# Attention in a fused kernel: the second head's matmuls one slot behind the first's, exponentials per head, no loops

### Which function is being tuned?

```python
q = to_tokens(_conv1x1(fmap, wq, gain_in))      # (8, 4096, 64), k and v likewise
AA = jnp.sum(q * q, axis=-1)
qk = jnp.einsum('bid,bjd->bij', q, k)
sim = -(AA[:, :, None] + AA[:, None, :] - 2.0 * qk) * scale
attn = jax.nn.softmax(sim, axis=-1)
out = jnp.einsum('bij,bjd->bid', attn, v)
...
x = x + _L0_conv_ref(_gn(x), L0_conv_wq, L0_conv_wk, L0_conv_wv, L0_conv_wo)
x = x + _L1_conv_ref(_gn(x), L1_conv_inhibition_filter)
```

### Which lines change?

In a step TensorE now has 20 slots of two matmuls, five per block. The first head has its four score matmuls at places 0 to 3 and its maximum matmul at place 4; the second head has its maximum at place 0 and its scores at places 1 to 4. Each maximum asks for one ring bank, where a pair asked for two, and the banks go to the second head first. Semaphores for scores and probabilities count heads, not blocks, and ScalarE takes one exponential of 512 columns per head and block. The loops over tiles on the three engines become straight code, and waits for a count of zero or less are dropped. The products with v, the GpSimd additions and the loads keep their order; their waits have the new counts. The core of the diff:

```diff
-TURN_BEFORE = 9
+TURN_BEFORE = 10
-MAXIMA_BEFORE = (4, 8, 12)
...
         def use_of(c, s, h):
-            u = 8 * ((c - 1) % NCH) + 2 * s + h
+            u = 8 * ((c - 1) % NCH) + 2 * s + 1 - h
             return u + (u >= DEN_USE) + (u + 1 >= TURN_USE)
 
         def taken_through(tile, c, s, h):
 
-            return UNITS * (tile - 1) + 8 * c + 2 * s + h + 1
+            return UNITS * (tile - 1) + 8 * c + 2 * s + 1 - h + 1
 
         @block.sync
...
-            def maximum_pair(tile, slot, c, s, start):
-
-                if s == 0:
+            def maximum_ahead(tile, slot, c, s, h, start):
+
+                if s == 0 and h == 1:
                     ahead = tile + 1 if c else tile + 2
                     if c == 0:
-                        pe.wait_ge(qm_loaded[slot], 16 * QM_DMAS * (ahead // 2 + 1))
-                    pe.wait_ge(km_loaded[c], 16 * KM_DMAS * (ahead // NCH + 1))
-                for h in range(2):
-                    bank_free(tile, use_of(c, s, h), start)
-                for h in range(2):
-                    maximum(slot, c, s, h, ring[:, use_of(c, s, h) % RING, :]).then_inc(max_ready, 1)
+                        wait(pe, qm_loaded[slot], 16 * QM_DMAS * (ahead // 2 + 1))
+                    wait(pe, km_loaded[c], 16 * KM_DMAS * (ahead // NCH + 1))
+                bank_free(tile, use_of(c, s, h), start)
+                maximum(slot, c, s, h, ring[:, use_of(c, s, h) % RING, :]).then_inc(max_ready, 1)
 
...
-            def score(tile, slot, jt, term, start):
+            def score(tile, slot, jt, h, term, start):
                 if term == 0 and not (start and jt < 2):
-                    pe.wait_ge(probs_ready, JT * tile + jt - 1)
+                    wait(pe, probs_ready, 2 * (JT * tile + jt - 2) + h + 1)
                 if term == 3 and jt == 0:
-                    pe.wait_ge(r_loaded[slot], 32 * (tile // 2 + 1))
+                    wait(pe, r_loaded[slot], 32 * (tile // 2 + 1))
                 keys = slice(jt * P, (jt + 1) * P)
-                for h in range(2):
-                    rows = slice(h * D, (h + 1) * D)
-                    weight = k_ext[rows, keys] if term == 3 else k_hl[rows, term % 2, keys]
-                    moving = q_ext[rows, slot, :] if term == 3 else q_hl[rows, slot, term // 2, :]
-                    last = nc.tensor.matmul(scores[:, jt % 2, h, :], weight, moving,
-                                            start=(term == 0), stop=(term == 3))
+                rows = slice(h * D, (h + 1) * D)
+                weight = k_ext[rows, keys] if term == 3 else k_hl[rows, term % 2, keys]
+                moving = q_ext[rows, slot, :] if term == 3 else q_hl[rows, slot, term // 2, :]
+                last = nc.tensor.matmul(scores[:, jt % 2, h, :], weight, moving,
+                                        start=(term == 0), stop=(term == 3))
                 if term == 3:
                     last.then_inc(scores_ready, 1)
 
             def times_v(tile, jt):
-                pe.wait_ge(probs_ready, JT * tile + jt + 1)
+                wait(pe, probs_ready, 2 * (JT * tile + jt + 1))
                 for h in range(2):
                     last = nc.tensor.matmul(out_ps[h * D:(h + 1) * D, :], v_sb[:, jt, h * D:(h + 1) * D],
                                             probs[:, jt % PSLOTS, h, :], start=(jt == 0), stop=(jt == JT - 1))
                 last.then_inc(probs_used, 1)
 
...
+
+                    for i in range(5 * STEP):
                         if step == STEPS - 1 and i == TURN_BEFORE and ahead:
                             turn_maxima(tile + 1, chunk_ahead=(ahead == 2))
-                        if maxima and i in MAXIMA_BEFORE:
-                            maximum_pair(tile, 1 - slot if chunk else slot, chunk, MAXIMA_BEFORE.index(i), start)
-                        score(tile, slot, STEP * step + i // 4, i % 4, start)
-                    if maxima:
-                        maximum_pair(tile, 1 - slot if chunk else slot, chunk, 3, start)
+                        for h in range(2):
+                            b, place = divmod(i, 5)
+                            taking = place == (0 if h else 4)
+                            if not taking:
+                                score(tile, slot, STEP * step + b, h, place - h, start)
+                            elif maxima:
+                                maximum_ahead(tile, 1 - slot if chunk else slot, chunk, b, h, start)
 
                     if step == 0 and not start:
                         for jt in range(JT - STEP, JT):
                             times_v(tile - 1, jt)
                     if step == 1 and not start:
...
-                for h in range(2):
+                for h in (1, 0):
                     bank_free(-1, use_of(0, s, h), True)
-                for h in range(2):
+                for h in (1, 0):
                     maximum(1, 0, s, h, ring[:, use_of(0, s, h) % RING, :]).then_inc(max_ready, 1)
-            attend(0, 0, start=True)
-            attend(1, 1)
-            attend(2, 0)
-            with pe.Fori(0, (TILES - 6) // 2, 1) as k:
-                attend(2 * k + 3, 1)
-                attend(2 * k + 4, 0)
-            attend(TILES - 3, 1)
-            attend(TILES - 2, 0, ahead=1)
-            attend(TILES - 1, 1, ahead=0)
+            for tile in range(TILES):
+                attend(tile, tile % 2, start=(tile == 0), ahead=min(2, TILES - 1 - tile))
             for jt in range(JT - STEP, JT):
                 times_v(TILES - 1, jt)
...
-            def exponentials(tile, jt, start):
-                act.wait_ge(scores_ready, JT * tile + jt + 1)
-                if not (start and jt < PSLOTS):
-
-                    act.wait_ge(probs_used, JT * tile + jt - PSLOTS + 1)
+            def exponentials(tile, jt, h, start):
+                wait(act, scores_ready, 2 * (JT * tile + jt) + h + 1)
+                if h == 0 and not (start and jt < PSLOTS):
+
+                    wait(act, probs_used, JT * tile + jt - PSLOTS + 1)
                     before = tile if jt >= PSLOTS else tile - 1
                     j = (jt - PSLOTS) % JT
                     if j in POOL_JTS:
-                        act.wait_ge(pool_added, POOL_OPS * before + pool_ops_through(j))
+                        wait(act, pool_added, POOL_OPS * before + pool_ops_through(j))
                     else:
-                        act.wait_ge(dma_added, 16 * (len(DMA_JTS) * before + DMA_JTS.index(j) + 1))
-                nc.scalar.activation(probs[:, jt % PSLOTS, :, :], scores[:, jt % 2, :, :], ACT.Exp,
+                        wait(act, dma_added, 16 * (len(DMA_JTS) * before + DMA_JTS.index(j) + 1))
+                nc.scalar.activation(probs[:, jt % PSLOTS, h, :], scores[:, jt % 2, h, :], ACT.Exp,
                                      scale=0.25).then_inc(probs_ready, 1)
 
...
-                    exponentials(tile, jt, start)
+                    for h in range(2):
+                        exponentials(tile, jt, h, start)
                     if jt == STEP and not start:
                         copy_out(tile - 1)
                     if jt == 3 * STEP - 1 and not start:
                         copy_denominators(tile - 1)
 
-            attend(0, start=True)
-            attend(1)
-            with act.Fori(0, TILES - 2, 1) as k:
-                attend(k + 2)
+            for tile in range(TILES):
+                attend(tile, start=(tile == 0))
             copy_out(TILES - 1)
             copy_denominators(TILES - 1)
 
...
             def maxima(ahead, c, blocks=range(4)):
 
                 for s in blocks:
-                    for h in range(2):
+                    for h in (1, 0):
                         taken = taken_through(ahead, c, s, h)
-                        dve.wait_ge(max_ready, taken)
+                        wait(dve, max_ready, taken)
                         if c == 0 and s == 0:
-                            dve.wait_ge(max_turned, ahead)
+                            wait(dve, max_turned, ahead)
                         else:
-                            dve.wait_ge(max_read, taken - 2)
+                            wait(dve, max_read, taken - 2)
                         maximum(c, s, h, ring[:, use_of(c, s, h) % RING, :]).then_inc(max_read, 1)
...
             maxima(1, 0, range(0, 2))
             copy_maxima(0, (0, 0))
             maxima(1, 0, range(2, 4))
-            attend(0, 0, start=True)
-            attend(0, 1)
-            attend(1, 0)
-            with dve.Fori(0, (TILES - 6) // 2, 1) as k:
-                attend(k + 1, 1)
-                attend(k + 2, 0)
-            attend(TILES // 2 - 2, 1)
-            attend(TILES // 2 - 1, 0, ahead=1)
-            attend(TILES // 2 - 1, 1, ahead=0)
+            for tile in range(TILES):
+                attend(tile // 2, tile % 2, start=(tile == 0), ahead=min(2, TILES - 1 - tile))
             sum_denominators(TILES - 1, 1)
             for part in range(2):
```

(103 more changed lines are left out.)

8 lines of the change are left out of this document (4 added, 4 removed).

### What did one profiled run look like?

The page is one execution under the profiler, slowest core; times in us unless marked ns, Lnnn a source line. Parts: engine busy times, 40 slices in busy tenths (PEclk is TensorE's granted clock), DMA queues, the critical chain, the costliest instruction groups (busy, mean ns, idle before and its releaser), DMA issues. The chain is left out here.

```text
span 2936.6 us, 50822 instructions
## 1 busy us (share of the span) xinstructions
PE 2796.1 (95%) x16420; PEld 1553.3 (53%) x16420; DVE 1872.1 (64%) x2601; ACT 1248.1 (43%) x1378; POOL 1907.6 (65%) x1085
## 2 busy tenths in 40 slices
PE   4999689999999999999999999999999999999797
PEld 3888445555455555454555454545554545555385
DVE  6332576666676666666666666666666666674267
ACT  2444134444444444444444444444444444444313
POOL 1111257777777777777777777777777777777503
PEclk9999789999999999999999999999999999999898
DMA  5444634444466644444556444445664444444543
GB/s 215 152 155 154 194 81 93 101 101 101 98 125 146 146 100 102 96 101 102 123 137 156 98 101 100 101 96 116 138 167 101 101 97 101 104 95 91 142 168 115
DMA packets 178978, 353.06 MB, mean 120 GB/s; under 512 B 47651, under 2 KB 64609, under 8 KB 177697
## 3 DMA queue, kind: packets, MB, share of 16 engines
q0 software_dynamic: 55296, 201.35, 34.2%
q1 hardware_dynamic: 123424, 148.31, 15.7%
HBM read 89.03 MB, written 59.11 MB: 50 GB/s over the span
## 5 line engine op out<-in xcount | busy, mean ns | idle before, releaser
L767 DVE SCALAR_TENSOR_TENSOR p_run_max<-p_ring,p_aa_col,p_run_max 128x512 f32<-128x512 f32 x1922 | 1316.9, 747 | 683.6 <-PE p_ring L590 674.6
L727 ACT ACTIVATE p_probs<-p_scores 128x1024 f32<-128x1024 f32 x1024 | 1050.2, 1027 | 1229.5 <-PE p_scores L633 1170.1
L886 POOL TENSOR_TENSOR p_den_pool<-p_den_pool,p_probs 128x1024 f32<-128x1024 f32 x576 | 1446.6, 2511 | 167.8 <-ACT p_probs L727 135.5
L641 PE MATMUL p_out<-p_probs,p_v 128*64 128x512 f32 x4096 | 935.5, 599 | 0.0
L633 PE MATMUL p_scores<-p_q_hl,p_k_hl 64*128 64x512 f32 x6144 | 921.3, 401 | 9.8 <-issue 6.7
L633 PEld LDWEIGHTS p_scores<-p_q_hl,p_k_hl 64*128 64x128 f32 x6144 | 560.4, 185 | 303.5 <-issue 219.7
L641 PEld LDWEIGHTS p_out<-p_probs,p_v 128*64 128x64 f32 x4096 | 271.3, 136 | 503.7 <-issue 498.0
L590 PE MATMUL p_ring<-p_q_max,p_k_max 64*128 64x512 f32 x1984 | 472.6, 469 | 29.1 <-DVE p_run_max L767 13.2
L895 POOL DMA_DIRECT2D p_den_dma<-p_probs x352 | 308.9, 878 | 257.6 <-DMA p_den_dma<-p_probs 203.5
L633 PE MATMUL p_scores<-p_q_ext,p_k_ext 64*128 64x512 f32 x2048 | 408.0, 390 | 0.0
L590 PEld LDWEIGHTS p_ring<-p_q_max,p_k_max 64*128 64x128 f32 x1984 | 192.3, 184 | 303.7 <-DVE p_run_max L767 253.9
(11 more groups left out here) (115 smaller groups left out, 1538.6 us busy)
## 6 DMA issues: line engine op xcount, KB each, us to landing
p_den_dma<-p_probs POOLq DMA_DIRECT2D x384, 512.0 KB, 4.5
q_scratch<-p_qk_st SPq DMA_DIRECT2D x32, 512.0 KB, 2.8
k_scratch<-p_qk_st SPq DMA_DIRECT2D x32, 512.0 KB, 2.8
p_q_hl<-q_scratch SPq DMA_DIRECT2D x32, 512.0 KB, 4.9
p_k_hl<-k_scratch SPq DMA_DIRECT2D x32, 512.0 KB
p_x<-x_in SPq DMA_DIRECT2D x8, 1024.0 KB, 12.2
v_scratch<-p_v_and_sq SPq DMA_DIRECT2D x32, 256.0 KB, 2.3
p_q_max<-q_scratch SPq DMA_DIRECT2D x32, 256.0 KB, 3.6
```

The lines of the kernel that those rows point to most:

```text
L641: last = nc.tensor.matmul(out_ps[h * D:(h + 1) * D, :], v_sb[:, jt, h * D:(h + 1) * D], probs[:, jt % PSLOTS, h, :], start=(jt == 0), stop ...
L727: nc.scalar.activation(probs[:, jt % PSLOTS, :, :], scores[:, jt % 2, :, :], ACT.Exp, scale=0.25).then_inc(probs_ready, 1)
L767: return nc.vector.scalar_tensor_tensor(out=run_max[:, h, :], in0=scored, scalar=own, in1=run_max[:, h, :], op0=ALU.add, op1=ALU.max)
L886: nc.gpsimd.tensor_tensor(den_pool[:, slot, :, :], before, probs[:, jt % PSLOTS, :, :], ALU.add).then_inc(pool_added, 1)
```

### What were the times without the change?

| what | before |
| --- | --- |
| median of 3 runs (lowest to highest) | 2940.29 us (2940.21 to 2947.28) |
| profiled execution, its time | 2938.41 us |
| profiled execution, its span | 2936.6 us |
| TensorE busy (PE) | 2796.1 us, 95% |
| VectorE busy (DVE) | 1872.1 us, 64% |
| ScalarE busy (ACT) | 1248.1 us, 43% |
| GpSimd busy (POOL) | 1907.6 us, 65% |
| mean granted clock of TensorE | 0.982 |

### Faster or slower?

Run time went down by 5.1%.

| what | before | after |
| --- | --- | --- |
| median (lowest to highest) | 2940.25 us (2939.56 to 2947.28) | 2790.09 us (2787.18 to 2798.15) |
| profiled execution's span | 2936.6 us | 2785.4 us |
| PE, DVE, ACT, POOL busy | 95, 64, 43, 65% | 96, 68, 47, 69% |
| mean granted clock | 0.982 | 0.982 |

The ratio after to before is 0.9493, with a 95% interval of 0.9477 to 0.951: 150 us less. The granted clock is the same, so it plays no part. TensorE runs the same 16420 matmuls.

What follows compares the result with a forecast made beforehand. The prediction took TensorE as the limit in attention, with waits inside its busy time. Its terms, 160 + 10 - 35 = 135 us, led from 2940 to 2805 us; it forecast 2808 us, range 2770 to 2875 us.

Steps and rivals of the forecast that it cites:

- The wait on the ring: In attention's scoring steps: maxima no longer wait for two free banks, 0.65 us off each of about 248 steps, 160 us.
- Straight code: At the seam of TensorE's tile loop, 2.28 us of issue: removing it gives perhaps 10 us more.
- Exponentials per head: On ScalarE: exponentials double in number, about 1.16 us per block against 1.10 us of slots, costing almost nothing.
- GpSimd: GpSimd's DMA additions in attention: busy 59.4 of 76 us, little room at 67 us a tile, so 35 us taken back.
- The strongest way to the other side: On TensorE: separate waits per head break the pairs, 225 us lost, time near 3005 us; slower given 0.08.

### Why the prediction came out right, and which of its terms did not

**The main cause.** The kernel went from 2940 to 2790 us because the matmuls toward the row maxima no longer wait for VectorE to empty their three-bank ring. (A step is the work on four key blocks, with the v products at its end; a slot is two matmuls, one per head.) With the heads put back in step, and straight code and exponentials per head kept, the kernel took 2951.5 us: the order is worth 161 us. With the old order and VectorE reading half of each bank it took 2779.9 us (one run), against 2953.0 us with whole reads; 14 us of that lie ahead of the steps, and the other 160 us are what the old order paid for the wait in straight code. The order's 161 us have two parts. Asking for one bank instead of two, with the heads in step, gave 2891.1 us (60 us); some 45 to 50 us of these, by my estimate from the steps (0.2 of 0.26 us), undo a delay that only straight code with two asks in a row has (below). The rest (101 us) came with the shift of the second head by a slot, which moves its maxima to the front of each block: VectorE's first read then comes 0.60 us into a step, not 1.46 us. No run separates that lead from the shift of the scores; part of these 101 us also needs the exponentials per head (below).

**The wait on the ring (forecast: 0.65 us off each of 248 steps, 160 us): right in cause, a third too large.** Against the looped kernel, from which it was reckoned, a step saved 0.45 us (8.97 to 8.52). It saved 0.65 us only in the 40 steps of the kernel before that lie outside its loop and took 9.17 us. Together that is some 120 us; the other 30 us of the 150 are the loop's seams, which went away. That the order measured 161 us in straight code, close to the 160 us forecast, is luck: straight code had made the old order's wait longer. I took a slot for 0.22 us and everything above it for waiting. With the half reads, where nothing waits in most steps, five slots take 1.15 us, and the last pair stands 0.35 us ahead of the v products. That leaves less to win than I booked. The VectorE page of the Trainium skill ("VectorE: DVE Perf Modes", the errata section's table) has a cost of 120 cycles plus the columns at 0.96 GHz for a read from PSUM; by it a read of 512 columns is an estimated 658 ns. The trace agrees: the starts are 0.66 to 0.67 us apart where VectorE is never kept waiting, although each row shows some 745 ns; the forecast had taken 0.70 us.

**Straight code (forecast: 10 us gained): the step that failed.** Written out alone, on all three engines, it made the kernel before slower: 2953.0 us, ratio 1.0035 (1.0022 to 1.0048). Looped code paused for 2.28 us of "issue" soon after a tile's start, and stretches with such a seam were 2 to 4 us longer; I saw the seam and booked it as pure gain. "Runtime: NRT & Kernel Launch" of the Trainium skill (instruction fetch mechanics) says that a taken branch can stall the fetch and that kernels prefer unrolling; the seams fit the first half, and the second did not pay here. The seams were worth some 30 us. But without loops the 208 steps that had been looped took 9.18 us instead of 8.97, 44 us more in all, and all of it in the ring's waits (pairs 1.33 to 1.41 us apart, not 1.24 to 1.35). With TensorE's loop kept and the rest straight, the time was 2936.8 us and the step 8.97: the 0.2 us is TensorE's. The traces show where it lies. After the end of the read that a pair waits for, TensorE loads the pair's weights after 0.05 us in the loop, and after 0.12 us in straight code that asks for two banks in a row, where a semaphore instruction of 0.05 us stands ahead of the load in most pairs. Straight code that asks for one bank at a time has no such instruction there and loads after 0.05 us again. So the cost belongs to two asks in a row in straight code, not to straight code alone; that the extra instruction causes it is likely, and was not tested. The kernel after asks singly and so does not pay it. Whether its order would be faster still with TensorE's loop was not run.

**Exponentials per head (forecast: almost no cost): right, but they were more than harmless.** One exponential for both heads in the new order gave 2838.7 us, 49 us slower, since a head's score bank comes free later and a block's first slot waits (0.43 us from the slot ahead, where 0.23 is undisturbed). With the heads in step they made next to no difference (2951.5 against 2953.0 us). I had missed that the shift of the second head leans on them.

**GpSimd (forecast: 35 us taken back): did not happen.** In the trace of after no exponential waited for GpSimd or its DMAs; in that of before eight did, for 25.2 us in all. GpSimd's additions took 2582 ns instead of 2511, and its idle time took that up: ahead of the additions it fell from 167.8 to 47.9 us. Here a busy share near 80% with 16 buffers ahead was no limit, but it was not far from one. In the kernel with the half reads, whose steps were 0.1 us shorter still, eight exponentials waited for the DMA additions (27.4 us in all). Two of its steps took 13 to 14 us; in one, VectorE waited 6.85 us for these additions and TensorE 3.81 us for VectorE.

**The strongest way to the other side (separate waits break up the pairs of matmuls): not seen.** Two matmuls of different heads start within 0.00 to 0.04 us of each other in most slots, and up to 0.16 us apart in a step's last block.

So the forecast of 2808 us was 18 us above the result with terms that missed in opposite ways: 35 us too much for GpSimd, 20 us too much for straight code (10 gained against 10 lost), and 3 us between the sum and the forecast. That so little was left is in part luck.

### What carries over to other kernels?

Where a producer fills a small ring for a slower reader in bursts, start the burst as early in the stretch as possible (101 us here) and ask for each bank just ahead of its own use (60 us here, most of it only because the code was straight). To test whether a gap belongs to the reader, shorten the reader's work and leave the producer alone. A loop's seam is only half of its account: write the loop out alone and time it before booking the seam as gain, or compare the looped steps with those outside the loop in the trace you have: here 8.97 with 9.18 us.

### What did the runs show of the hardware that was not expected?

- With two asks in a row, TensorE's straight code resumed later from VectorE's semaphore than its looped code: weights 0.12 us behind the end of the read against 0.05, which is 0.2 us a step. With one ask at a time, straight code resumed after 0.05 us.
- Instructions overlap at their ends, so mean durations overstate a chain. Exponentials of 128x512 last 599 ns on average, but six in a row took 3.11 us, so they start about 0.50 us apart ((3.11 - 0.60) / 5). Two cost about 1.0 us, not the 1.16 us I had reckoned from one copy's duration.

```profile
1504.90 3.11 ACT L720 ACTIVATE p_probs<-p_scores 128x512 f32<-128x512 f32 x6
```
